# Masked level evictions reordered around the growth step, and small work moved from VectorE to Pool and ScalarE

### What is the reference?

```
def step(S, inp):
    rt, dt, kt, vt, at, bt = inp
    sa = jnp.einsum('bhij,bhj->bhi', S, at)
    S = S * dt[:, :, None, :] + sa[..., None] * bt[:, :, None, :] + vt[..., None] * kt[:, :, None, :]
    y = jnp.einsum('bhij,bhj->bhi', S, rt)
    return (S, y)
...
x = x + attn0(layernorm(x)) + ffn0(layernorm(x))   # ffn0: 8 experts, the best 2, silu(x W1) * (x W3) times W2
x = x + attn1(layernorm(x)) + ffn1(layernorm(x))   # attn1: a window of 64; ffn1: 8 experts and a shared one
return x
```

### What was edited?

Six things. (1) A level's steps are now one block: matmuls of both pairs, eviction of the first pair ("keep"), grow, eviction of the second pair, and a pause ("rest") takes the place of the pause at grow, into which weave deals other steps. (2) The decay of the doubled block is computed on Pool, under a semaphore of its own, so matmuls wait for three products. (3) The diagonals (L = 0) are copied whole by ACT and then cut to the diagonal by a selection on Pool, ahead of the L = 1 eviction. (4) Level 16 of the full groups goes from DVE to ACT. (5) The low parts of the split weights (w_lo) are subtracted on Pool. (6) x_parts stands earlier, and four fillers stand later: the two dealt before each inverse go ahead of it, and the chunks in series from X of the fifth on get more.

```diff
-PAUSE = {"grow": 24}
+PAUSE = {"rest": 24}
...
-            s += [("lev", L, pair) for pair in HEAD_PAIRS[T]] + [("grow", L, T)]
+            one, two = HEAD_PAIRS[T]
+            s += [[("lev", L, one), ("keep", L, one), ("lev", L, two), ("grow", L, T), ("keep", L, two)], ("rest", L, T)]
...
-         ("low", 0, "w"), *filler(2), ("low", 0, "a"), *filler(2), ("logit0",), ("route0",),
+         ("low", 0, "w"), *filler(2), ("low", 0, "a"), *filler(2), ("logit0",), ("x_parts",), ("route0",),
...
-    s += [("inv0", 0), *filler(2), ("turn", 0), ("tok", 0), *filler(1)]
+    s += [*filler(2), ("inv0", 0), ("turn", 0), ("tok", 0), *filler(1)]
     s += weave(levels(1), inverse(0), filler(6))
...
-    s += [("inv0", 1), *filler(2), ("turn", 1), ("tok", 1), ("bonus",), *filler(2)]
-    s += weave(inverse(1), [(k, c) for c in range(NB) for k in "XUS"], filler(7))
+    s += [*filler(2), ("inv0", 1), ("turn", 1), ("tok", 1), ("bonus",), *filler(1)]
+    s += weave(inverse(1), [(k, c) for c in range(NB) for k in "XUS"], filler(4))
...
-    s += [("X", NB), *filler(n // 4), ("U", NB), *filler(n // 4), ("S", NB), ("Y", NB),
-          ("X", NB + 1), *filler(len(fill) // 2), ("U", NB + 1), *filler(len(fill)), ("S", NB + 1), ("Y", NB + 1), ("gn", 0),
+    s += [("X", NB), *filler(1), ("U", NB), *filler(1), ("S", NB), ("Y", NB),
+          ("X", NB + 1), *filler(1), ("U", NB + 1), *filler(1), ("S", NB + 1), *filler(len(fill)), ("Y", NB + 1), ("gn", 0),
...
 # Pool
+                if kind == "w_lo":
+                    ...
+                    pool.tensor_tensor(W_parts[:, i % W_SLOTS, 1, :], (W1 if which == "hid" else W3)[:, cols(k)], W_parts[:, i % W_SLOTS, 0, :],
+                                      ALU.subtract).then_inc(*makes("W_split"))
+                if kind == "keep" and arg[0] == 0:
+                    for g in arg[1]:
+                        pool.wait_ge(*is_taken(f"lev0_{g}"))
+                        v = A[:, units(g)].rearrange("p u (q s) t -> p (u q) s t", s=2)[:, :, 0, :]
+                        pool.affine_select(out=v, in_=v, compare_op=ALU.is_ge, fill=0.0, base=0,
+                                           pattern=[[0, v.shape[1]], [1, P]], channel_multiplier=-1).then_inc(*makes("diagonal_cut"))
...
+                    pool.tensor_tensor(block_decay[2 * L][:, T * G:(T + 1) * G], dv[:, :, 0], dv[:, :, 1], ALU.mult).then_inc(*makes(f"block_grown{T}"))
...
 # ScalarE
-                if kind == "lev" and arg[0] >= 32:
+                if kind == "keep" and arg[0] == 0:
+                    ...
+                        act.activation(dst, bank(f"lev0_{g}")[:, 0:n * P].rearrange("p (s t) -> p s t", s=n), ACT.Copy).then_inc(*takes(f"lev0_{g}"))
+                if kind == "keep":
                     for g in arg[1]:
-                        late_level(arg[0], g)
+                        if arg[0] >= (32 if g in PAST_GROUPS else 16):
+                            late_level(arg[0], g)
...
 # VectorE
-                    dve.tensor_tensor(block_decay[2 * L][:, T * G:(T + 1) * G], dv[:, :, 0], dv[:, :, 1], ALU.mult).then_inc(*makes(f"grown{T}"))
...
 # TensorE
-                        pe.wait_ge(*made(f"grown{T}", 4 * LEVELS.index(L)))
+                        pe.wait_ge(*made(f"grown{T}", 3 * LEVELS.index(L)))
```

More of the change, by code:

```diff
@@ L151, in weave @@
     for i, steps in enumerate(lists):
[L152 to L157, removed]
+        steps = [s if isinstance(s, list) else [s] for s in steps]
+        spans = [sum(PAUSE[s[0]] if s[0] in PAUSE else cost(s) for s in group) for group in steps]
+        for n, group in enumerate(steps):
+            spread.append(((sum(spans[:n]) + spans[n] / 2) / sum(spans), i, group))
+    return [s for _, _, group in sorted(spread, key=lambda x: x[:2]) for s in group]
 def schedule():
@@ L199, in levels @@
             if L == LEVELS[0]:
-                s += [("lev", 0, pair) for pair in HEAD_PAIRS[T] if pair[0] in FULL_GROUPS]
-            s += [("lev", L, pair) for pair in HEAD_PAIRS[T]] + [("grow", L, T)]
+                for pair in HEAD_PAIRS[T]:
+                    s += [[("lev", 0, pair), ("keep", 0, pair)]] if pair[0] in FULL_GROUPS else []
+            one, two = HEAD_PAIRS[T]
+            s += [[("lev", L, one), ("keep", L, one), ("lev", L, two), ("grow", L, T), ("keep", L, two)], ("rest", L, T)]
         return s
@@ L206, in schedule @@
          ("miu", 0, "w"), ("miu", 0, "a"), ("low", 0, "k"), ("mix", 1), ("miu3", "r"), *filler(1), ("miu", 0, "v"),
-         ("low", 0, "w"), *filler(2), ("low", 0, "a"), *filler(2), ("logit0",), ("route0",),
+         ("low", 0, "w"), *filler(2), ("low", 0, "a"), *filler(2), ("logit0",), ("x_parts",), ("route0",),
          ("proj", 0, "k"), ("proj", 0, "w"), ("proj", 0, "a"), *filler(1), ("proj", 0, "r"), ("norm", 0), *filler(1),
-         ("miu3", "g"), ("miu", 1, "k"), *filler(1), ("normb", 0), ("x_parts",), ("low", 0, "g"), ("miu", 1, "w"),
+         ("miu3", "g"), ("miu", 1, "k"), *filler(1), ("normb", 0), ("low", 0, "g"), ("miu", 1, "w"),
          ("proj", 0, "v"), *filler(1), ("proj", 0, "g"), ("miu", 1, "a"), *filler(1), ("miu", 1, "r"), *filler(1),
@@ L215, in schedule @@
     s += weave(levels(0), own + filler(2) + [("normb", 1)])
-    s += [("inv0", 0), *filler(2), ("turn", 0), ("tok", 0), *filler(1)]
+    s += [*filler(2), ("inv0", 0), ("turn", 0), ("tok", 0), *filler(1)]
     s += weave(levels(1), inverse(0), filler(6))
-    s += [("inv0", 1), *filler(2), ("turn", 1), ("tok", 1), ("bonus",), *filler(2)]
-    s += weave(inverse(1), [(k, c) for c in range(NB) for k in "XUS"], filler(7))
+    s += [*filler(2), ("inv0", 1), ("turn", 1), ("tok", 1), ("bonus",), *filler(1)]
+    s += weave(inverse(1), [(k, c) for c in range(NB) for k in "XUS"], filler(4))
     s += [("Y", FIRST)]
-    n = len(fill)
-    s += [("X", NB), *filler(n // 4), ("U", NB), *filler(n // 4), ("S", NB), ("Y", NB),
-          ("X", NB + 1), *filler(len(fill) // 2), ("U", NB + 1), *filler(len(fill)), ("S", NB + 1), ("Y", NB + 1), ("gn", 0),
+    s += [("X", NB), *filler(1), ("U", NB), *filler(1), ("S", NB), ("Y", NB),
+          ("X", NB + 1), *filler(1), ("U", NB + 1), *filler(1), ("S", NB + 1), *filler(len(fill)), ("Y", NB + 1), ("gn", 0),
           ("X", NB + 2), ("gn_root", 0), later[0], ("U", NB + 2), ("gn_scale", 0), ("S", NB + 2), ("Y", NB + 2),
@@ L812, in step @@
                                        ALU.mult).then_inc(*makes("ra_ready"))
+                if kind == "w_lo":
+                    which, k = arg
+                    i = split_no(which, k)
+                    pool.wait_ge(*made("W_rounded", i + 1))
+                    if i >= W_SLOTS:
+                        pool.wait_ge(*is_filled(split_names[i - W_SLOTS]))
+                    pool.tensor_tensor(W_parts[:, i % W_SLOTS, 1, :], (W1 if which == "hid" else W3)[:, cols(k)], W_parts[:, i % W_SLOTS, 0, :],
[6 more added lines that the diff above has]
+                                           pattern=[[0, v.shape[1]], [1, P]], channel_multiplier=-1).then_inc(*makes("diagonal_cut"))
                 if kind == "grow":
@@ L819, in step @@
                     if m:
-                        pool.wait_ge(*made(f"grown{T}", 4 * m))
+                        pool.wait_ge(*made(f"grown{T}", 3 * m))
+                        pool.wait_ge(*made(f"block_grown{T}", m))
                     G, F = TOK // (2 * L), P // (2 * L)
@@ L985, in step @@
                     act.activation(ra[:, 1, tile_cols(T)], kn[:, tile_cols(T)], ACT.Copy, scale=-1.0).then_inc(*makes("ra_ready"))
-                if kind == "lev" and arg[0] >= 32:
+                if kind == "keep" and arg[0] == 0:
                     for g in arg[1]:
-                        late_level(arg[0], g)
+                        act.wait_ge(consts, 1)
+                        act.wait_ge(*is_filled(f"lev0_{g}"))
+                        dst = A[:, units(g)].rearrange("p u (q s) t -> p (u q) s t", s=2)[:, :, 0, :]
+                        n = dst.shape[1]
+                        act.activation(dst, bank(f"lev0_{g}")[:, 0:n * P].rearrange("p (s t) -> p s t", s=n), ACT.Copy).then_inc(*takes(f"lev0_{g}"))
+                if kind == "keep":
+                    for g in arg[1]:
+                        if arg[0] >= (32 if g in PAST_GROUPS else 16):
+                            late_level(arg[0], g)
                 if kind == "inv" and arg[2] == "V":
@@ L1159, in early_level @@
             def early_level(L, g):
-                m, name, u = LEVELS.index(L) if L else 0, f"lev{L}_{g}", units(g)
+                m, name, u = LEVELS.index(L), f"lev{L}_{g}", units(g)
                 dve.wait_ge(consts, 1)
                 dve.wait_ge(*is_filled(name))
[L1164 to L1169, removed]
+                if g in PAST_GROUPS:
                     n = 2 * len(GROUPS[g])
@@ L1184, in early_level @@
                     src = bank(name)[:, 0:n * HALF].rearrange("p (s g t) -> p s g t", s=n, t=L)
-                if L > (1 if g in PAST_GROUPS else 0):
```

(15 more changed lines are left out.)

### Where does the old version spend its time?

The page is one execution under the profiler, slowest core; times in us unless marked ns, Lnnn a source line. Parts: engine busy times, 40 slices in busy tenths (PEclk is TensorE's granted clock), DMA queues, the critical chain, the costliest instruction groups (busy, mean ns, idle before and its releaser), DMA issues. The chain is left out here.

```text
span 340.4 us, 7460 instructions; the slowest of 8 cores (325.6 to 340.4 us)
## 1 busy us (share of the span) xinstructions
PE 296.4 (87%) x2826; PEld 241.8 (71%) x2826; DVE 191.0 (56%) x473; ACT 127.4 (37%) x299; POOL 101.8 (30%) x155
## 2 busy tenths in 40 slices
PE   6899979799596688999999998679968779999995
PEld 5424645468485587788888897468957678898995
DVE  4564576776977867264333045626754553646663
ACT  2345662266611002552312122444645422244431
POOL 7169465122610312158000002422222224242420
PEclk9999999999987979799995587878999978999999
DMA  7910000000000000000000006650000000000000
GB/s 164 312 53 3 1 0 2 1 1 2 0 4 0 3 2 2 2 0 4 4 2 0 2 0 173 184 199 4 2 0 2 1 0 3 17 2 0 2 2 15
DMA packets 3074, 9.95 MB, mean 29 GB/s; under 512 B 224, under 2 KB 1760, under 8 KB 2784
## 3 DMA queue, kind: packets, MB, share of 16 engines
q1 hardware_dynamic: 3040, 9.48, 9.4%
HBM read 9.22 MB, written 0.26 MB: 28 GB/s over the span
## 5 line engine op out<-in xcount | busy, mean ns | idle before, releaser
L1520 PE MATMUL bank<-x_parts,F_parts 128*128 128x256 f32 (+1 forms) x270 | 53.5, 333 | 11.4 <-DVE hid L1470 4.4
L1520 PE MATMUL bank<-experts,hid 128*128 128x128 f32 (+1 forms) x416 | 53.3, 293 | 1.6 <-DVE hid L1362 0.8
L1520 PEld LDWEIGHTS bank<-x_parts,F_parts 128*128 128x128 f32 x270 | 38.7, 197 | 19.1 <-issue 16.1
L1520 PEld LDWEIGHTS bank<-experts,hid 128*128 128x128 f32 (+1 forms) x416 | 49.5, 203 | 3.7 <-issue 2.5
L1087 ACT ACTIVATE act<-bank 128x512 f32<-128x512 f32 x36 | 21.9, 609 | 36.1 <-PE bank L1520 35.7
L863 POOL CAST F_parts<-mix_chain 128x512 fp32r<-128x512 f32 x12 | 7.3, 610 | 93.7 <-DMA mix_chain<-in_F 48.2
L1520 PE MATMUL bank<-ra,bk 64*128 64x128 f32 (+1 forms) x292 | 23.4, 303 | 6.6 <-DVE block_decay L1294 6.6
L1520 PEld LDWEIGHTS bank<-ra,bk 64*128 64x128 f32 x292 | 20.5, 211 | 8.9 <-DVE block_decay L1294 7.0
L1470 DVE SCALAR_TENSOR_TENSOR hid<-act,bank 128x512 f32<-128x512 f32 x36 | 24.4, 681 | 4.0 <-ACT act L1087 3.7
L1188 DVE COPY_PREDICATED A_layer<-level_mask,bank 128x512 f32<-128x512 int32 (+1 forms) x30 | 22.5, 822 | 4.9 <-issue 3.5
L1080 ACT ACTIVATE bk<-bank,neg_max 128x128 f32<-128x128 f32 x64 | 17.4, 383 | 18.3 <-DVE neg_max L1452 18.3
(11 more groups left out here) (235 smaller groups left out, 563.4 us busy)
## 6 DMA issues: line engine op xcount, KB each, us to landing
experts<-in_W SPq DMA_DIRECT2D x3, 768.0 KB, 13.9
experts<-in_F SPq DMA_DIRECT2D x1, 2304.0 KB, 13.1
mix_chain<-in_F SPq DMA_DIRECT2D x1, 1024.0 KB, 7.2
pack_proj<-in_pack_proj SPq DMA_DIRECT2D x1, 804.0 KB, 9.8
xd_inv<-in_F SPq DMA_DIRECT2D x1, 768.0 KB, 6.8
x_tile<-in_x SPq DMA_DIRECT2D x2, 256.0 KB, 3.8
mix_chain<-in_F SPq DMA_DIRECT2D x1, 512.0 KB, 3.9
pack_mix<-in_pack_mix SPq DMA_DIRECT2D x1, 485.0 KB, 7.7
```

The lines of the kernel that those rows point to most:

```text
L1520: return pe.matmul(dst, lhsT, rhs, start=start, stop=stop, skip_group_check=onto)
```

### How fast was the old version?

| | |
|---|---|
| median of 3 runs | 341.67 us (341.23 to 343.64) |
| profiled execution | 342.07 us; span of its slowest core 340.4 us |
| spans of the 8 cores | 325.6 to 340.4 us |
| granted clock of those two cores | 0.969 and 0.920 of full speed |
| PE busy on the slowest core | 296.4 us (87%) |
| DVE busy | 191.0 us (56%) |
| ACT busy | 127.4 us (37%) |
| Pool busy | 101.8 us (30%) |

### What did the forecast say?

PE was taken as the limit over most of the span, but DVE's chain in tile 1's levels; a little over half of 14.7 us of PE waits, 8 us, off 341.7 gave about 334 us, range 327.5 to 340.

### Did it help?

Change in run time: -4.3%.

The changed kernel takes 328.08 us (median of 4 runs, 327.16 to 332.63), against 341.45 us before: 13.4 us less. The ratio is 0.957, with a 95% interval of 0.949 to 0.964; by it the gain is 14.8 us. The forecast of 334 us, 8 us less than before, was right in its direction and too small.

A forecast was written before the change was run, and what follows sets the result against it.

The forecast's parts named there:

- The order of growth and eviction, on which the forecast rested: Tile 1's levels: matmuls would wait only for the first pair's copies and the growth; PE had stood still 3.29 us.
- the 14.7 us: PE's waits the change reaches: 8.8 us for the block decay, 3.5 for the low parts, 2.4 for x_parts.
- the sum: Whole kernel: a little over half of 14.7 us of PE waits comes back, 8 us, so 341.7 - 8 = about 334 us.
- The earlier x_parts and the low parts of the weights: Taken off DVE's critical order; PE's waits reached are 2.4 us for x_parts and 3.5 us for the low parts.
- The later fillers: Behind the recurrence: fillers dealt later may fill some idle time; counted as nothing.
- The way to the other side: A second low-clock stretch of PE costs about 7 us, ending near 343 us; slower by over 1% given 0.08.
- the sum's main term: Tile 1's levels: PE's wait for the block decay, 8.8 of the 14.7 us that the change reaches.

### Why was the prediction right in its direction and too small?

The main cause of the measured 13.4 us, as far as the runs part it, is the work taken off VectorE in the levels: the diagonals, level 16 and the block decay. With that work alone put back, the changed kernel takes 333.1 us, 5.0 us more, and its mean core is 5.0 us slower too (328.5 against 323.5 us). The order of growth and eviction, on which the forecast rested, brings 1.5 us when it is put into the kernel before by itself (340.0 against 341.6 us). With the level work off VectorE on top of it the time is 335.6 us, 4.5 us less. The other three parts, an earlier x_parts, the low parts on Pool and the later fillers, bring the last 7.5 us (328.1 us). About half of that seems to be the spread of the cores and no wait: over the three executions of each that the ratios count, the kernel without these three parts stands at 326.9 us for the mean span and 333.3 us for the slowest, the changed kernel at 323.5 and 326.0 us. So the mean core gains 3.4 us and the slowest 7.3 us, though the first figure is uncertain, since the three means of the kernel without them lie at 320.1, 328.8 and 331.8 us.

Point by point:

- The next level's matmuls were taken to wait behind the second pair's copies and the block decay, and that wait, 8.8 of the 14.7 us from which the sum took 8 us, was to be cut by taking both out of the chain. This is the step that failed: the forecast counted a vanished wait as time, and left out the inverse that shares both queues. The wait did go, but in tile 1's levels another took its place. On the slowest core TensorE waited there 6.6 us for the growth and 0.4 us for the inverse's copies before, and 0.4 and 4.6 us after; the length went from 53.9 to 53.3 us on the mean core. VectorE works through its queue in order, and the inverse of tile 0 runs beside these levels. What was put ahead for the growth put the inverse's copies back behind the second pair, and TensorE, which takes its matmuls in order too, now stood still for the inverse: 3.41 us at the very place where it had stood still 3.29 us for the growth. With the old order put back in the changed kernel the trade is undone (5.2 us for the growth, 0.4 us for the inverse), and TensorE is idle 7.4 us in these levels instead of 8.2. With the order alone its idle time there rises from 8.8 to 10.9 us; only with the level work off VectorE is it back at 8.2 us. The levels of tile 0, which have no inverse beside them, did gain: 34.2 to 30.7 us, and 2.0 us of that is lost when the old order is put back. No run puts the inverse's copies ahead of the second pair's, which would test the trade most directly.
- The earlier x_parts and the low parts of the weights were to give part of their waits of 2.4 and 3.5 us. This held for x_parts: the head (all that stands ahead of tile 0's levels) is 2.0 us shorter (50.5 us), and 52.5 us again in the run in which x_parts, low parts and fillers were put back together. The entry to tile 1's levels, from the turn of tile 0's A to their first matmul, shrank from 6.7 to 3.4 us, but the low parts alone do not explain it: with them back on VectorE it stays at 3.5 us. The order by itself holds 1.9 us of it; with the old deal of fillers put back 1.0 us of it is lost.
- The later fillers were counted as nothing. That is right for the mean core in the second inverse and the last chunks (60.5 us with the old deal put back, 60.4 without), and wrong for the slowest, which sets the time. With the old deal of fillers these take 56.7 us on one core and 65.2 us on another of the same execution before; with the new deal they take 59.7 to 61.5 us. The best core loses 3.0 us, the worst gains 3.7 us. With the old deal put back alone the kernel took 330.1 us.
- The way to the other side was that a denser stretch ahead brings on a second stretch at the low clock. In the changed kernel it did not: the stretch that was there became shorter on the slowest core, from 22.4 to 13.7 us in the last chunks, and the whole time at the low clock on the mean core stayed near where it was (43.0 us before, 41.5 after). With the order alone something like it did happen: the time at the low clock in the second inverse and the last chunks rose from 13.9 to 21.3 us on the mean core, and these were 3.2 us longer. So of what the order gains ahead of tile 1's levels (5.9 us on the mean core), 2.3 us go in these levels and 3.2 us behind them. That the order brings on the low clock is not shown.

So waits at the head and at the entry gave 5.3 us on the mean core, 1.9 of them by the order; the order, whose wait was thought the largest term, gave 1.5 us of time by itself; and the sum had no term for room in VectorE's queue and none for the spread of the cores' clocks. That the time still came out below 334 us is not to the credit of the sum's main term. Undone one by one, order (1.5), low parts (2.3), fillers (2.0) and level work (5.0) make 10.8 of 13.4 us; x_parts was not undone alone. How the low parts come to 2.3 us when no stretch of the mean core is more than 0.9 us longer for them stays open: over three executions of each, the mean core takes 323.7 us with them back and 323.5 without, the slowest 328.4 and 326.0.

That Pool is slower did not decide it. The Trainium skill ("GPSIMD Engine Reference", 4.1 Engine selection) advises VectorE for elementwise work and calls GpSimd about twice as slow with two inputs. The trace agrees roughly, with 1.7 and 2.7 times: a low part takes 454 ns on Pool (median) and took 269 ns on VectorE (mean in tile 1's levels), the first block decay 1116 ns (mean) against 410 ns. The move of the level work, part of it to ScalarE, paid all the same, since Pool had room (2.6 of 15 us busy from 90 to 105 us before) and VectorE's queue was what TensorE waited for.

### What carries over to other kernels?

A wait that vanishes from the list is not yet time: when two chains share an in-order queue, ask which instruction of the other chain is now behind the one that was moved, and who waits for it. Where one engine's queue was the limit, taking work out of it helped (5.0 us), even onto an engine that needed about twice the time; reordering it helped one chain at the cost of the other. And when the slowest of eight cores counts, compare the spread of the cores as well as their mean: here a deal of work that was 3.0 us worse on the best core was 3.7 us better on the worst, which sets the time.

### What did the runs show of the hardware that was not expected?

TensorE can stay at the lower of its two clocks, 1.2 GHz, for long while its records show it working. Before the change, on the slowest core:

```profile
core 4: us, PE busy (x) PEld busy (x) DVE busy (x) ACT busy (x) POOL busy (x), PEclk, DMA share, GB/s
175.00:181.00 6.00, 6.00 (x38) 4.56 (x37) 1.12 (x2) 1.66 (x4) 0.00 (x0) 0.78 0.00 0
181.00:187.00 6.00, 6.00 (x42) 5.20 (x42) 2.45 (x7) 0.63 (x2) 0.00 (x0) 0.50 0.00 0
187.00:193.00 6.00, 5.63 (x30) 4.96 (x29) 0.52 (x3) 0.83 (x3) 0.00 (x0) 0.50 0.00 0
193.00:199.00 6.00, 6.00 (x33) 5.65 (x31) 0.23 (x1) 0.56 (x2) 0.00 (x0) 0.52 0.01 3
```

It fell with TensorE busy in 6.00 of 6.00 us, in a run of transposes and 64x64 products, and stayed at half for some 20 us of nearly full busy time, over the chunks' own small matmuls with few fillers among them (16 products of 128x128 from 179.7 us on, and 16 from 196.1 us on). On core 7 of the changed kernel, at the same place of the program:

```profile
core 7: us, PE busy (x) PEld busy (x) DVE busy (x) ACT busy (x) POOL busy (x), PEclk, DMA share, GB/s
...
170.00:176.00 6.00, 6.00 (x31) 6.00 (x31) 0.69 (x1) 0.83 (x3) 0.00 (x0) 0.53 0.00 0
176.00:182.00 6.00, 6.00 (x65) 5.50 (x64) 1.54 (x4) 1.43 (x4) 0.00 (x0) 1.00 0.00 0
```

Here it is back at full clock by 176 us, after fillers of 128x128 products have come in between. The Trainium skill ("TensorE: Matmul & The Clock Gate", What's actually happening) says that the low clock is the default and that activity releases it. These rows agree that it comes back under load; they also show that being busy by the records (17.63 of 18 us from 181 to 199 us) did not bring it back for some 20 us. That the fillers are what brings it back is not shown: with the fillers alone put back to their old places, four cores of one execution are at the low clock for 3.4 us in the last chunks and four for 17.1 to 23.2 us, on the same list of steps, and the runs do not show why.
